# The last four heads' values with queries in rows, straight into the bank of the turned strips; strips turned quad by quad

### What is the reference?

```python
x = x + attn_a(layernorm(x))   # gated linear recurrence over the tokens
x = x + ffn(layernorm(x))      # dense layer plus low-rank experts, top 2 of 8
x = x + attn_b(layernorm(x))   # 16 heads of 8, below
x = x + ffn(layernorm(x))
...
scores = jnp.einsum('bthd,bshd->bhts', q, k) / np.sqrt(D)
attn = jax.nn.softmax(scores, axis=-1)
out = jnp.einsum('bhts,bshd->bthd', attn, v).reshape(B, T, C)
return out @ Wo.T + bo
```

### Which lines change?

In stream 1, the last quad (heads 12 to 15) no longer goes through `av`, `take` and `strips`. A new step `upright` for each of the four heads takes `prob` as the weight and streams the 9 columns of v_ones, so that the queries lie in the partitions and the result lands in p_turn where a turned strip would have stood. `strips` is now a step for each quad, not for each pair. The order of all engines and the numbers of warming matmuls are another set throughout; of the order, the ends of two engines' lists are shown.

```diff
@@ ORDER, "scalar", its last lines @@
...
-score6.1 score7.1 shift2.1 take0.1 oT_out.0 score8.1 score9.1 score10.1 score11.1 score12.1 take1.1 score13.1 score14.1
-score15.1 take2.1 take3.1 ln4_xT.0 oT_out.1 f2_exp.0 ln4_xT.1 f2_exp.1 f2_ghT_out.0 f2_ghT_out.1""",
+score6.1 score7.1 oT_out.0 take0.1 shift2.1 score8.1 score9.1 score10.1 score11.1 take1.1 take2.1 score12.1 ln4_xT.0
+score13.1 score14.1 score15.1 oT_out.1 f2_exp.0 ln4_xT.1 f2_exp.1 f2_ghT_out.0 f2_ghT_out.1""",
@@ ORDER, "tensor", its last lines @@
...
-score7.1 av0.1 shift2.1 oT.0 score8.1 score9.1 score10.1 av1.1 score11.1 score12.1 wo.0 score13.1 score14.1 score15.1
-av2.1 strips0.1 av3.1 ln4_T.0 strips1.1 f2_routed.0 oT.1 wo.1 ln4_T.1 f2_routed.1 f2_ghT.0 f2_base.0 f2_out.0 f2_ghT.1
-f2_base.1 f2_out.1""",
+shift1.1 oT.0 score6.1 score7.1 av0.1 shift2.1 score8.1 score9.1 av1.1 score10.1 score11.1 wo.0 strips0.1 score12.1
+score13.1 av2.1 strips1.1 ln4_T.0 score14.1 score15.1 strips2.1 upright0.1 upright1.1 upright2.1 upright3.1 f2_routed.0
+oT.1 wo.1 ln4_T.1 f2_routed.1 f2_ghT.0 f2_base.0 f2_out.0 f2_ghT.1 f2_base.1 f2_out.1""",
@@ -99,9 +99,10 @@
 
 WARM_COLUMNS = 256
 WARM = {
-    "start": (22, 0), "ln1_T": (5, 0), "zg": (0, 1), "zk": (1, 0), "lev8": (1, 0), "lev128": (0, 6), "ln2_T": (2, 0),
-    "f1_routed": (0, 1), "ln3_T": (10, 1), "bv": (3, 0), "max4": (0, 4), "max8": (3, 0), "max9": (2, 0), "score0": (4,
-    0), "max12": (4, 0), "wo": (0, 4), "ln4_T": (0, 7), "f2_routed": (0, 4), "f2_ghT": (0, 3),
+    "start": (21, 0), "ln1_T": (6, 0), "q": (0, 1), "lev1": (2, 0), "lev2": (0, 4), "lev16": (0, 4), "lev64": (0, 2),
+    "ln2_T": (3, 0), "f1_routed": (0, 5), "f1_ghT": (1, 0), "f1_out": (1, 1), "ln3_T": (2, 0), "bqs": (5, 0), "bk": (1,
+    0), "bv": (13, 0), "stack0": (2, 0), "max4": (0, 4), "max8": (4, 0), "max9": (2, 0), "score0": (4, 0), "max12": (3,
+    0), "wo": (0, 1), "ln4_T": (0, 14), "f2_routed": (0, 3), "f2_out": (0, 1),
 }
 
 
...
@@ -566,7 +567,7 @@
                     quad = at.c * QUADS + n
                     act.wait_ge(av_mm.sem, quad + 1)
                     if quad >= QUAD:
-                        act.wait_ge(strips_T.sem, quad // 2 - 1)
+                        act.wait_ge(strips_T.sem, quad - QUAD + 1)
                     act.activation(o_strip[:, n % QUAD, :], p_o[:, 0, 0:T], ACT.Copy).then_inc(taken.sem, 1)
                 return step
 
@@ -930,16 +931,16 @@
                     mm.then_inc(av_mm.sem, 1)
                 return step
 
-            def strips(b):
-
-                def step(at):
-                    batch = at.c * BATCHES + b
-                    pe.wait_ge(taken.sem, 2 * batch + 2)
-                    bank_free(len(shifted), batch)
-                    turned.append(batch)
+            def strips(n):
+
+                def step(at):
+                    quad = at.c * QUADS + n
+                    pe.wait_ge(taken.sem, quad + 1)
+                    if n % 2 == 0:
+                        bank_free(len(shifted), quad // 2)
+                        turned.append(quad // 2)
                     for a in range(TILES):
-                        for q in range(2):
-                            mm = pe.transpose(tile(p_turn[:, 0, :], 2 * a + q), o_strip[:, (2 * b + q) % QUAD, a * P:(a + 1) * P], ident)
+                        mm = pe.transpose(tile(p_turn[:, 0, :], 2 * a + n % 2), o_strip[:, quad % QUAD, a * P:(a + 1) * P], ident)
                     mm.then_inc(strips_T.sem, 1)
                 return step
 
@@ -947,8 +948,27 @@
                 steps[f"max{n}"], steps[f"score{n}"] = max_scores(n), scores(n)
             for n in range(QUADS):
                 steps[f"av{n}"] = values(n)
-            for b in range(BATCHES):
-                steps[f"strips{b}"] = strips(b)
+            for n in range(QUADS):
+                steps[f"strips{n}"] = strips(n)
+
+            def upright(n):
+
+                def step(at):
+                    u, head = n % QUAD, at.c * HEADS + n
+                    if at.c < STREAMS - 1:
+                        return
+                    pe.wait_ge(exp_done.sem, head + 1)
+                    for a in range(TILES):
+                        first = (2 * a + n // QUAD % 2) * P + 32 * u
+                        for s in range(TILES):
+                            mm = pe.matmul(p_turn[:, 0, first:first + HD + 1], prob[:, head % BATCH, s, a * P:(a + 1) * P],
+                                           v_ones[at.c][:, s, n, :], start=s == 0, stop=s == TILES - 1)
+                    if n == HEADS - 1:
+                        mm.then_inc(strips_T.sem, 1)
+                return step
+
+            for n in range(HEADS - QUAD, HEADS):
+                steps[f"upright{n - HEADS + QUAD}"] = upright(n)
             for b in range(SHIFTS):
                 steps[f"shift{b}"] = max_rows(b)
 
@@ -1226,7 +1246,7 @@
                 def step(at):
                     c, batch = at.c, at.c * BATCHES + b
                     o = p_turn[:, 0, :].rearrange("p (a h r) -> p a h r", a=TILES, h=BATCH)
-                    dve.wait_ge(strips_T.sem, batch + 1)
+                    dve.wait_ge(strips_T.sem, 2 * batch + 2)
                     dve.reciprocal(rsum[:, c, b, :, :], o[:, :, :, HD]).then_inc(rsum_done.sem, 1)
                     dve.wait_ge(rsum_done.sem, batch + 1)
                     dve.tensor_tensor(o_n[c][:, :, b * BATCH * HD:(b + 1) * BATCH * HD].rearrange("p a (h d) -> p a h d", h=BATCH),
```

More of the change, by code:

```diff
@@ L61 @@
 ORDER = {
-    "sync": """x_load.0 x_load.1 place0.1 shift0.0 place1.1 place3.1 place4.1 place2.1 place5.1 shift1.0 shift2.0 shift0.1 shift1.1
+    "sync": """x_load.0 x_load.1 shift0.0 place0.1 place1.1 place3.1 place4.1 place2.1 place5.1 shift1.0 shift2.0 shift0.1 shift1.1
 shift2.1 store.0 store.1""",
-    "gpsimd": """ln1_rstd.0 ln1_rstd.1 tot1.0 tot2.0 tot4.0 tot8.0 tot16.0 tot32.0 tot1.1 tot2.1 tot4.1 tot8.1 tot16.1 x1b.0 ln2_rstd.0
-tot32.1 ln2_rstd.1 x1b.1 ln3_rstd.0 rot_q.0 rest_q.0 lo_q.0 ln3_rstd.1 rot_q.1 rest_q.1 shift0.0 lo_q.1 shift1.0
@@ L66 @@
-shift2.0 shift0.1 shift1.1 shift2.1 ln4_rstd.0 x3b.0 x3b.1 ln4_rstd.1""",
-    "scalar": """ln1_norm.0 ln1_xT.0 vo_out.0 tk.0 ln1_norm.1 tg.0 q_out.0 ln1_xT.1 scale1.0 scale2.0 scale4.0 scale8.0 tg.1 scale16.0
-tk.1 q_out.1 scale32.0 scale64.0 scale1.1 scale2.1 att.0 scale4.1 scale8.1 ln2_xT.0 scale16.1 scale32.1 scale64.1
+    "gpsimd": """ln1_rstd.0 ln1_rstd.1 tot1.0 tot2.0 tot4.0 tot8.0 tot16.0 tot32.0 tot1.1 tot2.1 tot4.1 tot8.1 x1b.0 tot16.1 ln2_rstd.0
+tot32.1 x1b.1 ln2_rstd.1 ln3_rstd.0 rot_q.0 rest_q.0 lo_q.0 ln3_rstd.1 rot_q.1 shift0.0 rest_q.1 lo_q.1 shift1.0
@@ L69 @@
+shift2.0 shift0.1 shift1.1 shift2.1 x3b.0 ln4_rstd.0 ln4_rstd.1 x3b.1""",
+    "scalar": """ln1_norm.0 ln1_xT.0 vo_out.0 tg.0 tk.0 ln1_norm.1 q_out.0 ln1_xT.1 scale1.0 scale2.0 tg.1 scale4.0 scale8.0 scale16.0
+q_out.1 scale32.0 tk.1 scale64.0 scale1.1 scale2.1 att.0 scale4.1 scale8.1 ln2_xT.0 scale16.1 scale32.1 scale64.1
 f1_exp.0 att.1 f1_ghT_out.0 ln2_xT.1 ln3_norm.0 f1_exp.1 ln3_xT.0 f1_ghT_out.1 hi_q.0 hi_k.0 mid_q.0 mid_k.0 ln3_norm.1
-stack0.0 ln3_xT.1 hi_q.1 stack1.0 hi_k.1 stack2.0 stack3.0 shift0.0 mid_q.1 mid_k.1 score0.0 score1.0 score2.0 score3.0
@@ L71 @@
-shift1.0 take0.0 shift2.0 score4.0 score5.0 score6.0 score7.0 score8.0 score9.0 take1.0 score10.0 score11.0 score12.0
+stack0.0 ln3_xT.1 stack1.0 stack2.0 hi_q.1 hi_k.1 shift0.0 mid_q.1 stack3.0 mid_k.1 score0.0 score1.0 score2.0 shift1.0
+score3.0 take0.0 score4.0 shift2.0 score5.0 score6.0 score7.0 score8.0 score9.0 take1.0 score10.0 score11.0 score12.0
 score13.0 score14.0 shift0.1 score15.0 take2.0 take3.0 score0.1 score1.1 score2.1 score3.1 score4.1 shift1.1 score5.1
-score6.1 score7.1 shift2.1 take0.1 oT_out.0 score8.1 score9.1 score10.1 score11.1 score12.1 take1.1 score13.1 score14.1
@@ L84 @@
-av2.1 strips0.1 av3.1 ln4_T.0 strips1.1 f2_routed.0 oT.1 wo.1 ln4_T.1 f2_routed.1 f2_ghT.0 f2_base.0 f2_out.0 f2_ghT.1
-f2_base.1 f2_out.1""",
-    "vector": """ln1_stats.0 ln1_norm.0 ln1_stats.1 k.0 ln1_norm.1 g.0 v_out.0 qm.0 scale1.0 scale2.0 diag.0 scale4.0 keep1.0 scale8.0
-keep2.0 scale16.0 g.1 scale32.0 keep4.0 k.1 keep8.0 qm.1 scale64.0 scale1.1 scale2.1 att.0 scale4.1 diag.1 keep1.1 x1.0
-ln2_stats.0 keep2.1 scale8.1 keep4.1 scale16.1 keep8.1 v_out.1 f1_max.0 scale32.1 f1_rank.0 scale64.1 att.1 f1_weigh.0
+score6.1 score7.1 oT_out.0 take0.1 shift2.1 score8.1 score9.1 score10.1 score11.1 take1.1 take2.1 score12.1 ln4_xT.0
@@ new lines @@
+score13.1 score14.1 score15.1 oT_out.1 f2_exp.0 ln4_xT.1 f2_exp.1 f2_ghT_out.0 f2_ghT_out.1""",
+    "tensor": """ln1_T.0 vo.0 zg.0 zk.0 v.0 q.0 ln1_T.1 lev0.0 zg.1 lev1.0 v.1 lev2.0 q.1 lev4.0 zk.1 lev8.0 lev16.0 lev32.0 lev64.0
+lev0.1 lev1.1 lev128.0 y.0 lev2.1 lev4.1 ln2_T.0 lev8.1 f1_routed.0 lev16.1 lev32.1 lev64.1 lev128.1 y.1 f1_ghT.0
+f1_base.0 f1_out.0 ln2_T.1 f1_routed.1 f1_base.1 ln3_T.0 bqs.0 bq.0 bk.0 f1_ghT.1 bks.0 f1_out.1 bv.0 stack0.0 ln3_T.1
```

(17 more changed lines are left out.)

### What does the profiler show before the change?

One profiled execution on the slowest core, in us unless ns is written; L12 is line 12 of the kernel. 1 busy time (PEld: TensorE's weight loads), 2 busy tenths in 40 slices (PEclk: granted clock), 3 DMA queues, 4 the chain that ended last, 5 costly groups with the idle time before them and its releaser, 6 DMA issues.

```text
span 93.6 us, 1936 instructions; the slowest of 8 cores (90.7 to 93.6 us)
## 1 busy us (share of the span) xinstructions
PE 79.3 (85%) x677; PEld 51.3 (55%) x677; DVE 65.5 (70%) x214; ACT 47.9 (51%) x115; POOL 20.8 (22%) x55
## 2 busy tenths in 40 slices
PE   5999999999879876699978948999999998878480
PEld 3658888867657654468624313453444453655450
DVE  5364899999898897498798919459592063658850
ACT  2326788435214253609752718489499985311410
POOL 1022537160044057025040020002102005032000
PEclk9999999999999999999999998599999999999999
DMA  1928999100000000000206220000000000000011
GB/s 20 233 84 238 282 332 289 63 0 0 0 0 3 0 7 0 0 0 0 56 5 158 70 61 4 0 0 0 11 0 2 2 7 3 0 0 0 0 56 56
DMA packets 3409, 4.78 MB, mean 51 GB/s; under 512 B 264, under 2 KB 2888, under 8 KB 3144
## 3 DMA queue, kind: packets, MB, share of 16 engines
q1 hardware_dynamic: 3112, 4.14, 15.6%
q10 hardware_dynamic: 288, 0.53, 2.4%
HBM read 3.58 MB, written 0.26 MB: 41 GB/s over the span
## 4 chain that ended last, share of the span: by engine, by line
PE 44%; DVE 22%; DMA 10%; ACT 9%; issue 6%; POOL 5%; SPq 1%; DVEq 1%; POOLq 0%
PE p_o L928 7%; DMA x_in<-in_x 4%; PE p_max L862 4%; DVE neg_max L1221 3%; DMA stack<-parts 3%; PE p_score L909 3%; POOL tot L424 3%; PE p_score L588 3%; DVE ln_stats L985 3%; ACT prob L560 2%; DVE gated L1081 2%; DMA stack<-shift_rows 2%; PE gen L836 2%; PE p_max L588 2%; PE p_o L836 2%
## 5 line engine op out<-in xcount | busy, mean ns | idle before, releaser
L1221 DVE TENSOR_REDUCE neg_max<-p_max 128x2 f32<-128x512 f32 x32 | 20.5, 687 | 8.4 <-PE p_max L862 8.1
L560 ACT ACTIVATE prob<-p_score 128x512 f32<-128x512 f32 x22 | 12.3, 591 | 3.0 <-PE p_score L909 3.0
L862 PE MATMUL p_max<-stack 64*128 64x256 bf16 x64 | 9.0, 282 | 3.1 <-DMA stack<-parts 1.4
L408 POOL TENSOR_TENSOR ln_rstd<-ln_v,minus_half 128x2 f32<-128x2 f32 x8 | 5.9, 737 | 19.8 <-DVE ln_v L995 13.4
L928 PE MATMUL p_o<-prob,v_ones 128*9 128x256 f32 x128 | 8.8, 396 | 0.3 <-ACT o_strip L570 0.3
L909 PE MATMUL p_score<-stack 64*128 64x256 bf16 x44 | 8.2, 287 | 0.1
L501 ACT ACTIVATE gated<-gated 128x256 f32<-128x256 f32 x14 | 6.0, 425 | 2.5 <-DVE gated L1081 1.6
L862 PEld LDWEIGHTS p_max<-stack 64*128 64x128 bf16 x64 | 2.9, 95 | 7.6 <-DVE neg_max L1221 3.1
L588 PE MATMUL gen<-zeros 128*128 128x256 bf16 x27 | 5.8, 412 | 1.1 <-DVE zeros L969 1.1
L560 ACT ACTIVATE prob<-gen 128x512 f32<-128x512 f32 x10 | 5.9, 593 | 1.5 <-PE p_score L909 1.5
L436 POOL CAST neg_hi<-neg_max 128x8 bf16<-128x8 f32 (+1 forms) x6 | 1.2, 194 | 20.5 <-DVE neg_max L1221 20.5
(11 more groups left out here) (227 smaller groups left out, 179.0 us busy)
## 6 DMA issues: line engine op xcount, KB each, us to landing
select<-in_select SPq DMA_DIRECT2D x1, 1536.0 KB, 11.2
late<-in_late SPq DMA_DIRECT2D x1, 1062.5 KB, 6.7
stack<-parts SPq DMA_DIRECT2D x6, 128.0 KB, 2.5
early<-in_early ACTq DMA_DIRECT2D x1, 257.5 KB, 3.7
x_in<-in_x SPq DMA_DIRECT2D x2, 128.0 KB, 4.5
values<-in_values ACTq DMA_DIRECT2D x1, 256.0 KB, 4.8
out<-x SPq DMA_DIRECT2D x2, 128.0 KB, 1.8
masks<-in_masks SPq DMA_DIRECT2D x1, 128.0 KB, 2.0
```

The lines of the kernel that those rows point to most:

```text
L408: pool.tensor_tensor(m["rstd"][:, :], m["v"][:, :], minus_half[:, :], ALU.pow).then_inc(s["rstd_done"].sem, 1)
L560: act.activation(prob[:, n % BATCH, :, :], p_score[head % 3][:, 0, :].rearrange("p (a t) -> p a t", a=2), ACT.Exp, scale=float(HD) ** -0.5 ...
L862: mm = pe.matmul(p_max[use % 2][:, 0, a * T:(a + 1) * T], q_stack[c][rows, p, a * P:(a + 1) * P], k_stack[c][rows, p, :], start=True, stop ...
L1221: dve.tensor_reduce(neg_max[:, at.c, :, half, n // 2], p_max[use % 2][:, 0, :].rearrange("p (a s) -> p a s", a=TILES), X, ALU.max, negate= ...
```

### How long did it take before?

| | |
|---|---|
| time, median of 3 | 95.79 us (94.56 to 96.11) |
| the profiled execution | 95.42 us |
| its span, slowest core; all cores | 93.6 us; 90.7 to 93.6 us |
| granted clock of cores 0 and 6; of the others | 0.982; 0.996 to 1.000 |
| busy on the slowest core: PE, DVE, ACT | 79.3, 65.5, 47.9 us |
| chain that ended last: PE, DVE, DMA, ACT | 44%, 22%, 10%, 9% |
| largest part of the chain: `p_o` L928 | 7% |

### What happened to the run time?

New time over old: 1.025, so slower.

The changed kernel takes 98.41 us (median of 4 runs, 97.51 to 98.75) against 95.75 us before (94.56 to 96.11): a ratio of 1.025, 95% interval 1.018 to 1.032. It is slower, by at least 1.8%; whether by more than 2% the interval leaves open.

A forecast was written before the change was run, and what follows sets the result against it. The prediction took the writing of the second half of stream 1's o_n as what counts: 1.9 us gained, exponentials 2.0 to 2.5 later, o_n thus 0.1 to 0.6 later, 0.5 credited; near zero, 95.6 us, range 94.2 to 97.2.

The forecast's parts named there:

- the sum: End of stream 1's attention: 1.9 us gained, exponentials 2.0 to 2.5 later, 0.5 credited; near zero, 95.6 us.
- The strongest way to slower: wo.0 ahead of score12.1 on TensorE delays the third quad's product another microsecond: 97.8 us; slower by over 2% 0.16.
- the gain in the sum: Stream 1, last exponential to o_n: 1.3 us instead of 3.16, a gain of 1.9.
- The price of head 15: Behind head 15's exponential in stream 1: four matmuls with 128x128 float weights, taken as 0.60 us.
- the 1.3 that the forecast had: Last exponential to o_n: head 15's matmuls 0.60, reciprocal and product 0.62, handover about 0.1 us.
- The give-back on ScalarE: Third quad's copy ahead of score12.1: last exponential 2.0 to 2.5 us later, o_n 0.1 to 0.6 later.
- The credit of 0.5 us: Copying ln4_xT.0 before the last three exponentials, together with the reordered early stages: credited with 0.5 us.

### Why was the prediction wrong?

The main cause of the slower time is TensorE's clock. The 16 matmuls of the new form stream 9 columns each against a 128x128 float weight, and in or just behind a run of them the granted clock falls from 2.4 to 1.2 GHz, though the profile shows TensorE busy throughout. With the same passes streaming 128 columns into a memory bank that nothing reads, the clock stayed at 1.00 over the passes and 10 us beyond on seven of the eight profiled cores (on the eighth until 86 us), and the kernel took 95.53 us; with 9 columns into the same bank, on the same chip, it took 98.53 us. Those 3.0 us are more than the whole loss of 2.66 (98.41 less 95.75). The many executions bear it out: with 32 thin passes the mean clock was below 0.99 on all 8 cores in each of 12 executions of three kernels (the changed one, the new form in the old order, the thin stream into the unread bank), with the wide stream on 16 of 112 cores.

- **The forecast of about 95.6 us, between 94.2 and 97.2, failed by leaving the clock out.** No term of the sum and no rival held it. The strongest way to slower that was named, stream 0's projection pushing the third quad's product back by a microsecond, did not happen: on core 1 the product ran from 72.76 us, where the sum had it (72.80). With the clock held up by the wide stream 95.44 and 95.53 us were measured, the number that was forecast, but that would have been luck: the gain in the sum wasn't there, as the next points show.
- **The price of head 15 was mis-sized, and so was what stands behind the last exponential.** Head 15 was put at 0.60 us for "four matmuls with 128x128 float weights", from a row that counts four records. A float matmul leaves two records, so one head is eight records, by estimate 0.87 us at the 0.109 us that one took. And all four heads stand in line: TensorE reached the first of them at 75.40 on core 1, when only head 12's exponential was long done, and the 32 records took 3.64 us, where the row-strip product took 1.05. From the last exponential to o_n it took 3.16 us on core 1, as before, so the gain of 1.9 us was nil; on core 4, where the clock fell during the passes, it took 4.97. With half the passes left out the distance was 1.37 us, close to the 1.3 that the forecast had for all of them.
- **Why a pass costs this much:** the 32 records start about 0.11 us apart at a granted clock of 1.00 (3.48 us on the chain, by 32), the weight loads fill 3.65 us without a gap, and 128 columns streamed instead of 9 took 3.74. So the weight, not the stream, sets the pace. At a granted clock of 0.50 only 10 records fell in 2 us, about 0.2 us each. The Trainium skill, "TensorE: Matmul & The Clock Gate", section "LDWEIGHTS (loading the stationary operand)", gives a weight load as its columns divided by 1.2, in ns; an estimate from that page for 128 columns is 107 ns, and the trace at 1.00 agrees. The old form loaded 9 columns and streamed 256, four heads in different rows of one bank.
- **The give-back on ScalarE was right in its mechanism and nearly in size.** The copy of the third quad ahead of head 12's exponential was said to move that exponential to 74.1 to 74.6 and the end of the last to 76.6 to 77.2; on core 1 the trace shows 74.16 and 76.50, 1.86 us later than before. That o_n is later at full clock (79.66, not 77.80) is this delay alone, since the distance behind it didn't change.
- **The credit of 0.5 us didn't show.** It was given for stream 0's earlier copy and the reordered early stages. With the clock held up core 1 had its span 1.9 us longer than before (92.6 against 90.7), as much as o_n was later.
- **This delay shows little in the time, for a reason that the sum didn't hold.** With the clock held up the median core's span was about 93 us against 91 before, but the time only 0.65% longer. The time is that of the slowest core, and the kernel before has cores with a lowered clock too: in its profiled execution two had lost it between 57 and 63 us and ended at 93.3 and 93.6, beside 90.7 to 91.5 for the others, and in 24 of 26 further executions on two chips at least one core had a mean clock below 0.99 (38 of 208 cores). The loss of 2.66 us in the time hides more: on one chip the median core's span was 91.4 us before, 93.1 with the wide stream and 95.1 with the thin stream into the same bank, so an estimate from these is 1.7 us for the late exponentials and 2.0 for the clock.
- **The order and the warming are not the main cause.** The new form with the order and warming of before took 98.14 us and had the low clock on all cores, so the loss doesn't need them. The new order with the old form of the last quad took 95.60 us, 1.6% (0.4 to 2.9%) above before. There four cores lost the clock for a few microseconds in the profiled execution, two of them from 77 us on, and 10 of 32 over all; why they did stays open.
- **The low clock spreads.** From o_n to the attention's sum core 1 took 3.70 us instead of 2.63. On core 4, where the clock fell about 1.5 us into the passes, these took 5.45 us instead of 3.64, and 14 warming matmuls, 1.69 us long on core 1, took 2.89 and delayed the next transposes.

### What carries over to other kernels?

Turning a product round, so that the large operand becomes the weight and a few columns stream, trades one long stream for many weight loads: count the records, two for a float matmul, at the price of a 128-column load each (0.11 us here), and count all that stand in line, not the last head's alone. A run of matmuls that stream few columns can cost the clock while TensorE looks fully busy, so read the granted clock of the stretch behind it before reading the busy shares. That is shown here for 9 against 128 columns with 128x128 float weights, and for no width between. Padding the thin stream on a free bank is a quick way to learn whether the clock or the passes cost the time. Where the time is that of the slowest of eight cores, a delay that all cores share can hide behind the one core that was slow before; the median core's span shows it.

### What did the runs show of the hardware that was not expected?

- The clock fell with TensorE busy 2.00 of 2.00 us, in two stages running. The Trainium skill, "TensorE: Matmul & The Clock Gate", section "Part 1: The HAM clock gate", ties the halved clock to how busy TensorE has been and its low state to idleness; by that and by the busy rows the clock should have stayed up, and here the measurement decides against it. The thin and the wide stream, 98.53 and 95.53 us with TensorE busy alike over the passes, decide for the width of the stream.
- A pass with a 128x128 float weight takes nearly as long with 9 streamed columns (32 in 3.64 us) as with 128 (32 in 3.74 us).
- The moment of the fall differs from core to core in one execution: on core 4 at about 77.0 us, on core 1 not before 79. So did the length of the same 32 records, 3.64 us on core 1 and 5.45 on core 4.
- Half as many thin passes (16 records, 1.85 us) still lowered the mean clock below 0.99 on 78 of 96 cores, yet the kernel took 95.45 us.
